# Gated cross-attention with a routed expert layer: per-head keys, values and queries in place of merged key and value maps

### What is the reference?

```python
xn = layernorm(x)                                    # 4 x 1024 x 256
q = (xn @ W_q).reshape(4, 1024, 8, 64)
k = (ctx @ W_k).reshape(4, 154, 8, 64)               # ctx: 4 x 154 x 192
v = (ctx @ W_v).reshape(4, 154, 8, 64)
sim = where(mask, einsum('bihd,bjhd->bhij', q, k) / 8, -max)
att = einsum('bhij,bjhd->bihd', softmax(sim), v).reshape(4, 1024, 512)
x = x + tanh(g_xattn) * (att @ W_o + b_o)

h = layernorm(x).reshape(4096, 256)
scores = sigmoid(h @ gate_w.T)                       # 4096 x 32
sc = scores + e_bias
# 8 groups of 4 experts: score of a group = sum of its 2 largest sc; the best 4 groups stay,
# sc of the others becomes 0; of what stays the 6 largest are the token's experts
w = 2.5 * scores[chosen] / sum(scores[chosen])
moe = sum over chosen e of w_e * (relu(h @ up_e.T)**2 @ down_e.T)     # inner width 128
shared = relu(h @ shared_up.T)**2 @ shared_down.T                     # inner width 512
x = x + tanh(g_ffn) * (moe + shared)
```

### Which lines change?

Keys, values and queries are now computed for themselves. Scores are products of 64 rows (half of TensorE's rows), two heads after each other on the two halves, on top of a row product in bfloat16 that adds the mask. The value product writes each head's output, transposed, into half of the partitions, two heads on the two halves, and a product with the output weights follows. Two more copies by ScalarE (queries and head outputs) come with each tile. The transposes of a tile's probabilities come two tiles after its scores, and the output weights three tiles after. The router finds the chosen groups and experts by replacing maxima and comparing; slots come from the largest of masked keys. A seventh shared block moves in front of the expert pairs, the scatters start one tile later, and the expert weights are loaded in other pieces.

```diff
--- before.py
+++ after.py
@@ -28,24 +28,32 @@
-BANK_H = (3, 3, 2)
-BANK_0 = (0, 3, 6)
-MAP_HEADS = ([(0, 0), (2, 0), (4, 0)], [(1, 0), (3, 0), (5, 0)], [(6, 0), (6, 1)], [(7, 0), (7, 1)],
-             [(0, 1), (2, 1), (4, 1)], [(1, 1), (3, 1), (5, 1)])
+BANK_H = (3, 2, 3)
+BANK_0 = (0, 3, 5)
+CHUNK_AT = [DH * sum(len(CHUNK_HEADS[i]) for i in range(c)) for c in range(NCH + 1)]
+V_GROUPS = ((0, 4), (4, 8), (8, 10))
+V_SIZE = CHUNK_AT[NCH]
+V_AT = NT * D
+K_AT = V_AT + NB * V_SIZE
+PROB_AT = K_AT + MC * NB * J
+Q_AT = PROB_AT + NCH * P
+FIRST_Q = 15
+HEAD_ORDER = ((0, 0), (1, 1), (0, 1), (1, 2), (2, 2), (3, 3), (2, 3), (3, 4), (4, 4), (5, 6), (4, 5), (5, 7), (4, 6),
+              (6, 7), (7, 8), (6, 8), (7, 9))
-GAP = 6
+GAP = 7
...
-            for i, (a, b, tiles) in enumerate(((0, EARLY_1, 16), (EARLY_1, EARLY_2, 24), (EARLY_2, NE, 32))):
-                sp.wait_ge(s_av, tiles)
-                sp.dma_start(w_exp[:, a:b, :], w_moe[:, a:b, :]).then_inc(s_we[i], 16)
+            sp.wait_ge(s_xb, 4)
+            for i in range(2):
+                sp.wait_ge(s_xn1, NT // 2 * (i + 1))
+                sp.dma_start(w_exp[:, 8 * i:8 * i + 8, :], w_moe[:, 8 * i:8 * i + 8, :]).then_inc(s_we[i], 16)
+            sp.wait_ge(s_av, NT)
+            sp.dma_start(w_exp[:, 16:NE, :], w_moe[:, 16:NE, :]).then_inc(s_we[2], 16)
 
             sp.wait_ge(s_end, 1)
...
-            for T in range(NT + 10):
-                if T >= 10:
-                    scatter(T - 10)
+                    ).then_inc(s_sca[b % 3], 16)
+
+            for T in range(NT + 11):
+                if T >= 11:
+                    scatter(T - 11)
...
+            def save_q(T):
+                act.wait_ge(s_qp, T + 1)
+                A.activation(q_t[:, :, :].rearrange("p m n -> p (m n)"), ps[:, 6, :], ACT.Copy).then_inc(s_q, 1)
+
...
+            def save_heads(T):
+                act.wait_ge(s_hp, T + 1)
+                A.activation(att_t, ps[:, 7, :], ACT.Copy).then_inc(s_at, 1)
 
             def hidden(i, s):
...
-            for T in range(NT + 1):
-                if T % 4 == 3 and T >= 7:
-                    logits_exp((T - 7) // 4)
+            for T in range(NT + 3):
+                if T >= 3:
+                    save_heads(T - 3)
                 if T + 1 < NT:
                     save_x1t(T + 1)
-                if T >= 1:
-                    save_prob_t(T - 1, 0)
-                    save_prob_t(T - 1, 1)
-                    save_prob_t(T - 1, 2)
+                if 2 <= T < NT + 2:
+                    save_prob_t(T - 2, 0)
                 if T < NT:
-                    for q in range(3):
-                        exps(T, q)
-                if T % 4 == 2 and T >= 6:
-                    save_x2t((T - 6) // 4, 0)
-                    save_x2t((T - 6) // 4, 1)
+                    exps(T, 0)
+                if 2 <= T < NT + 2:
+                    save_prob_t(T - 2, 1)
+                    save_prob_t(T - 2, 2)
+                if T < NT:
+                    exps(T, 1)
+                if T % 4 == 0 and T >= 8:
+                    logits_exp((T - 8) // 4)
+                if T + 1 < NT:
+                    save_q(T + 1)
+                if T < NT:
+                    exps(T, 2)
+                if T % 4 == 3 and T >= 7:
+                    save_x2t((T - 7) // 4, 0)
+                    save_x2t((T - 7) // 4, 1)
...
+                V.tensor_tensor(group_2[:, :, 0:NG], first, other, ALU.add)
+                dve.drain()
+
+            def router_select(b):
                 for i in range(TB):
-                    V.max(best[:, i, :], first[:, i, :])
+                    V.max(best[:, i, :], group_2[:, i, :])
+                dve.drain()
+                V.memset(best[:, :, TOPG:8], -BIG)
                 dve.drain()
                 for i in range(TB):
-                    V.max_index(best_i[:, i, :], best[:, i, :], first[:, i, :])
-                dve.drain()
-                V.tensor_copy(best_f[:], best_i[:])
-                dve.drain()
-                V.tensor_tensor(hot_g[:], iota_e[:, 0:NG].unsqueeze(1).unsqueeze(1).broadcast_to([P, TB, TOPG, NG]),
-                                best_f[:, :, 0:TOPG].unsqueeze(3).broadcast_to([P, TB, TOPG, NG]), ALU.is_equal)
-                dve.drain()
-                V.tensor_reduce(chosen, hot_g[:].rearrange("p t k g -> p t g k"), op=ALU.max, axis=AX_X)
-                dve.drain()
-                V.tensor_tensor(masked[:].rearrange("p t (g e) -> p t g e", g=NG),
+                    V.match_replace(group_r[:, i, :], best[:, i, :], group_2[:, i, :], -2.0e38)
+                dve.drain()
+                V.tensor_tensor(chosen, group_r[:, :, 0:NG], group_2[:, :, 0:NG], ALU.not_equal)
+                dve.drain()
+                V.tensor_tensor(masked[:, :, 0:NE].rearrange("p t (g e) -> p t g e", g=NG),
                                 biased[:].rearrange("p t (g e) -> p t g e", g=NG),
                                 chosen.unsqueeze(3).broadcast_to([P, TB, NG, GE]), ALU.mult)
                 dve.drain()
-                V.tensor_scalar(masked[:], masked[:], 0.0, None, ALU.add)
-                dve.drain()
-
...
+            def queries(T):
+                pe.wait_ge(s_x1t, T + 1)
+                for m in range(MC):
+                    for c in range(KC):
+                        ins = M(ps[:, 6, m * P:(m + 1) * P], wq[:, c, m * P:(m + 1) * P], x1t[:, c, :],
+                                start=c == 0, stop=c == KC - 1, skip_group_check=True)
+                ins.then_inc(s_qp, 1)
...
+
+            for g, (kind, b, n) in enumerate(groups):
+                bank = RING_BANKS[g % 7]
+                if g >= 7:
+                    pe.wait_ge((s_ma, s_mv)[(g - 7) % 2], saved((g - 7) % 2, g - 7))
+                if kind == "k":
+                    for c in range(2):
+                        ins = M(ps[:, bank, 0:2 * J], wk[:, c, n * P:(n + 1) * P], ctx_w[:, c, 2 * b:2 * b + 2, P:P + J],
+                                start=c == 0, stop=c == 1)
+                else:
+                    base = CHUNK_AT[V_GROUPS[n][0]]
+                    for ch in range(*V_GROUPS[n]):
+                        for i, h in enumerate(CHUNK_HEADS[ch]):
+                            at = CHUNK_AT[ch] - base + i * DH
+                            win = P + ch * P - h * J
+                            for c in range(2):
+                                ins = M(ps[:, bank, at:at + DH], ctx_w[:, c, b, win:win + P], wv[:, c, h * DH:(h + 1) * DH],
+                                        start=c == 0, stop=c == 1, skip_group_check=True)
+                ins.then_inc(s_mp, 1)
+                if g == FIRST_Q:
+                    normed_1_t(0)
+                if g == FIRST_Q + 2:
+                    pe.wait_ge(s_wq, 32)
+                    queries(0)
+            normed_1_t(1)
+            pe.wait_ge(s_ma, saved(0, len(groups) - 1))
...
+            def bank_free(T, q):
+                if T >= 1:
+                    pe.wait_ge(s_exp, 3 * T - 2 + q)
+
+            def mask_row(b, q):
+                r = slice(DH, 2 * DH) if q == 2 else slice(0, DH)
+                return M(ps[:, q, 0:BANK_H[q] * J].rearrange("p (h j) -> p h j", j=J), ones_bf[r, :],
+                         mask_bf[r, b:b + 1, :].broadcast_to([DH, BANK_H[q], J]), start=True, stop=False,
+                         skip_group_check=True)
+
+            def head(b, m, half):
+                h = HALVES[m][half]
+                q = 0 if h < BANK_0[1] else 1 if h < BANK_0[2] else 2
+                r = slice(half * DH, (half + 1) * DH)
+                at = (h - BANK_0[q]) * J
+                return M(ps[:, q, at:at + J], q_t[r, m, :], k_all[r, m, b * J:(b + 1) * J], start=False, stop=True,
+                         skip_group_check=True)
+
+            def scores_0(T):
                 b = T // (NT // NB)
-                pe.wait_ge(s_x1t, T + 1)
-                if T % (NT // NB) == 0:
-                    pe.wait_ge(s_mfix, b + 1)
-                for q, nh in enumerate(BANK_H):
-                    if T >= 1:
-                        pe.wait_ge(s_exp, 3 * T - 2 + q)
-                    n = slice(BANK_0[q] * J, (BANK_0[q] + nh) * J)
-                    for c in range(KC):
-                        ins = M(ps[:, q, 0:nh * J], x1t[:, c, :], maps_a[b][:, c, n], start=c == 0, stop=c == KC - 1,
-                                skip_group_check=True)
-                    ins.then_inc(s_sc, 1)
-                    if q == 1 and T % 4 == 3 and T >= 7:
-                        logits((T - 7) // 4)
+                pe.wait_ge(s_q, T + 1)
+                bank_free(T, 0)
+                mask_row(b, 0)
+                bank_free(T, 2)
+                mask_row(b, 2)
+                mask_row(b, 1).then_inc(s_half, 1)
+                for m in range(2):
+                    head(b, m, 0)
+                    head(b, m, 1)
+                pe.wait_ge(s_half, 2 * T + 1)
+                head(b, 2, 0).then_inc(s_sc, 1)
```

(173 more changed lines are left out.)

342 lines of the change are left out of this document (135 added, 207 removed).

### What did one profiled run look like?

How to read it: one execution, slowest core, us unless ns; L and a number is a source line. 1 busy time by engine, 2 the same in 40 slices (tenths; PEclk the granted TensorE clock), 3 DMA queues, 4 the chain that set the end, 5 groups by cost and what they waited for, 6 DMA issues and landing times.

```text
span 848.5 us, 15714 instructions
## 1 busy us (share of the span) xinstructions
PE 794.2 (94%) x4385; PEld 624.7 (74%) x4385; DVE 509.1 (60%) x1582; ACT 375.7 (44%) x1104; POOL 502.8 (59%) x472
## 2 busy tenths in 40 slices
PE   5997999999999999999989999999999999999964
PEld 3874777776767777777656778889998878888853
DVE  2783335768687877877666214344444577766775
ACT  2333444444444444545434225565545554444530
POOL 3221222276878787878667724767767776766770
PEclk9998999999999999999999999999999999999986
DMA  9900000011236223422234745666666899989998
GB/s 305 311 1 1 0 1 1 1 67 61 87 146 245 74 83 116 167 82 81 82 130 162 273 127 156 206 198 208 208 196 203 291 344 351 331 284 293 328 308 302
DMA packets 76565, 144.50 MB, mean 170 GB/s; under 512 B 12609, under 2 KB 57794, under 8 KB 76098
## 3 DMA queue, kind: packets, MB, share of 16 engines
q1 hardware_dynamic: 51040, 63.89, 24.3%
q0 software_dynamic: 19968, 56.52, 18.0%
q10 hardware_dynamic: 5474, 23.09, 8.4%
HBM read 73.72 MB, written 69.73 MB: 169 GB/s over the span
## 4 chain that ended last, share of the span: by engine, by line
PE 82%; POOL 5%; DVE 5%; ACT 3%; issue 3%; DMA 2%; DVEq 1%; POOLq 0%; SPq 0%
PE ps L999 13%; PE ps L1024 13%; PE ps L1193 11%; PE ps L1214 10%; PE ps L1177 5%; PE ps L1086 5%; PE ps L1074 5%; PE ps L1013 4%; POOL token_parts L411 3%; PE ps L974 3%; PE ps L1203 3%; PE ps L947 2%; ACT att L469 2%; PE ps L1104 2%; PE ps L1095 2%
## 5 line engine op out<-in xcount | busy, mean ns | idle before, releaser
L411 POOL DMA_INDIRECT token_parts<-hid,place x224 | 220.6, 985 | 110.0 <-issue 60.6
L398 POOL DMA_INDIRECT routed_rows<-x_n,slots x168 | 169.9, 1011 | 51.1 <-issue 47.6
L999 PE MATMUL ps<-big,x1t 128*128 128x462 f32 (+1 forms) x384 | 143.0, 520 | 2.1 <-ACT att L456 1.7
L1024 PE MATMUL ps<-big,att 128*128 128x256 f32 x640 | 143.4, 379 | 0.0
L391 POOL TENSOR_TENSOR att<-att,rsum 128x1232 f32<-128x1232 f32 x32 | 71.9, 2247 | 112.1 <-DVE rsum L664 111.7
L1024 PEld LDWEIGHTS ps<-big,att 128*128 128x128 f32 x640 | 119.2, 190 | 14.7
L1193 PE MATMUL ps<-big,att 128*128 x896 | 120.8, 278 | 4.6 <-issue 2.0
L1193 PEld LDWEIGHTS ps<-big,att 128*128 128x128 f32 x896 | 110.1, 192 | 13.5 <-issue 12.7
L1214 PE MATMUL ps<-big,att 128*128 x448 | 115.4, 380 | 0.6 <-ACT att L543 0.6
L999 PEld LDWEIGHTS ps<-big,x1t 128*128 128x128 f32 x384 | 72.4, 193 | 58.9 <-issue 52.8
L537 ACT ACTIVATE att<-ps 128x512 f32<-128x512 f32 x112 | 66.9, 597 | 93.7 <-PE ps L1177 93.5
(11 more groups left out here) (196 smaller groups left out, 1089.2 us busy)
## 6 DMA issues: line engine op xcount, KB each, us to landing
mid<-routed_rows SPq DMA_DIRECT2D x224, 138.0 KB
big<-token_parts ACTq DMA_DIRECT2D x19, 768.0 KB
x_n<-token_parts ACTq DMA_DIRECT2D x9, 768.0 KB, 7.3
big<-in_w_moe SPq DMA_DIRECT2D x1, 4864.0 KB, 15.9
routed_rows<-pad_row SPq DMA_DIRECT2D x1, 4416.0 KB
routed_rows<-pad_row SPq DMA_DIRECT2D x32, 138.0 KB
x_all<-in_x SPq DMA_DIRECT2D x4, 1024.0 KB, 13.1
token_parts<-hid,place POOLq DMA_INDIRECT x224
```

The costliest lines, as they stand in the source:

```text
L398: nc.gpsimd.indirect_dma_start(rows, bass.IndirectOffsetOnAxis(ap=slots[:, t, k:k + 1], axis=0), normed(t), None).then_inc(s_sca[b % 2], 16)
L411: nc.gpsimd.indirect_dma_start(parts, bass.IndirectOffsetOnAxis(ap=place[:, p // 2 % 4, p % 2 * 2 + j:p % 2 * 2 + j + 1], axis=0), y_sb[:, ...
L999: ins = M(ps[:, q, 0:nh * J], x1t[:, c, :], maps_a[b][:, c, n], start=c == 0, stop=c == KC - 1, skip_group_check=True)
L1024: ins = M(ps[:, 7, 0:D], prob_t[:, c * P:(c + 1) * P], maps_u[b][:, c, :], start=c == 0, stop=c == NCH - 1)
```

### What were the times without the change?

| stretch of the span, us | what runs | TensorE busy, us | VectorE | ScalarE | GpSimd | granted clock |
|---|---|---|---|---|---|---|
| 20 to 107 | maps, first tiles | 79.39 | 48.40 | 35.16 | 17.06 | 0.96 |
| 130 to 400 | attention tiles and router | 262.74 | 205.18 | 128.76 | 182.09 | 1.00 |
| 400 to 460 | last tiles, shared expert | 56.05 | 39.69 | 22.68 | 42.43 | 0.97 |
| 460 to 505 | shared expert, last scatters | 45.00 | 9.32 | 14.72 | 26.97 | 1.00 |
| 505 to 835 | expert pairs | 308.70 | 188.51 | 160.60 | 220.62 | 0.98 |

### What did the forecast say?

It took TensorE to set the old pace and a ScalarE cycle of about 10.4 us the new tiles'; 18 and 10 us won, 5 and 8 lost, stated as 17 to 20 less, gave 828 us, range 798 to 852.

### What happened to the run time?

The kernel now needs 1.2% more time.

The changed kernel takes 857.85 us (median of 13 runs, 852.99 to 863.99) against 847.84 us for the kernel before in the same series: 1.0118 times as long, with a 95% interval of 1.0087 to 1.0148. It is slower by 10 us, and its runs scatter over 11 us where the kernel before scatters over 5 (845.41 to 850.62). The profiled execution took 853.45 us, span 851.6 us, granted clock 0.976. Other executions of it whose mean granted clock was 0.964 to 0.968 took 858.91 to 863.99 us.

What follows compares the result with a forecast made beforehand.

Steps and rivals of the forecast that it cites:

- loop through ScalarE: Attention tiles: ScalarE's exponentials and copies, with TensorE's products between them, form a cycle of about 10.4 us a tile.
- hides most of the blocks' extra products: Attention tiles: ScalarE's cycle of about 10.4 us also covers most extra block products, so tiles stay near 10.4 us.
- start -18: Before the first scores: key products of 8.3 us and value products of 15 to 29 put them near 50, 18 less.
- tiles -10: Attention tiles: each stays near 10.4 us, against 43.6 for four tiles before, winning roughly 10 us.
- lag +5: Attention tiles: the two tiles by which outputs come later give back about 5 us.
- seventh shared block +8: Around the expert pairs: the moved block costs up to 13.8 us before them, returns about 5 there; 8 lost.
- Less TensorE work in a tile: Attention tiles: TensorE's products and transposes add up to about 9.1 us a tile instead of 10.24.
- handovers in ScalarE's ring: Attention tiles, strongest way to slower: ScalarE's cycle stretches to 11.6 us, 32 tiles lose some 38, about 866; slower 0.15.

### Why was the prediction wrong?

The forecast was 828 us, faster, in a range of 798 to 852; the kernel takes 857.85 us, slower. The main cause: the change cut TensorE's work in four attention tiles from 42.3 to 39.1 us, but TensorE now waits for VectorE's router twice in every four tiles (about 2.3 us for the selected experts, 1.5 us for the normalised rows), and its granted clock falls to half behind some of these waits. With only these two groups of products moved one step back in TensorE's list, and ScalarE's copies of one of them with it, the kernel took 828.57 us, 0.9765 of the kernel before. That is 29 us less by the medians, and 23.7 us between the two profiled executions, 23.4 of them between the third tile's scores and the last tile's output: more than the whole slowdown of 10 us.

The step that failed is the price of the router in the tiles. The forecast said that a loop through ScalarE (its exponentials, then TensorE's next products, then ScalarE's copies and exponentials again) takes 10.4 us a tile, which "also hides most of the blocks' extra products" and so put waits for VectorE's router at nothing. The forecast's own terms (start -18, tiles -10, lag +5, seventh shared block +8) add up to -15 us, and not to the 17 to 20 that it stated; the profiled executions show -19.5, -0.8, +14.1 and +9.3 (the last with the router work below in it). The two terms that missed by 9 us each, the tiles and their end, stand where TensorE waits for VectorE. That the kernel with both product groups moved takes the 828 us of the forecast is luck: the forecast was for another order of TensorE's list.

- **Less TensorE work in a tile: right.** The forecast built a tile of about 9.1 us from half-array pairs for scores and head outputs. The head outputs were put at 2.2 us and took 2.11 (34 instructions); the queries, put at 1.73, took 1.78. A plain tile took 9.64 us (from the transposes at 199.49 to those at 209.13), in which TensorE waited 0.30 us.
- **The loop through ScalarE, 10.4 us a tile: too long.** The forecast charged 0.6 us for each head's exponentials by adding two busy times, that of the activation and that of reading its accumulator. They overlap. ScalarE in order of time after the change:

```profile
200.88 0.39 ACT L456 ACTIVATE big<-ps,nmax 128x154 f32<-128x154 f32 x1
201.15 0.21 ACT L456 ACTIVATION_READ_ACCUMULATOR big<-ps,nmax 128x1 f32 x1
201.25 0.40 ACT L456 ACTIVATE big<-ps,nmax 128x154 f32<-128x154 f32 x1
```

  One head starts 0.37 us after the other (200.88 to 201.25), so the five heads in the loop cost 1.2 us less than forecast. The 0.30 us that TensorE waited in the plain tile were for these exponentials: the loop does close a plain tile, but at 9.64 us. This error alone would have made the kernel faster than forecast.
- **"Hides most of the blocks' extra products": wrong, and the step that failed.** The forecast treated the router of every four tiles as products alone. But the output weights of a tile now come three tiles late and in the middle of a tile; the residual sum and the router pieces come behind them, and TensorE asks for their results at the end of that same tile. One such tile, with the output weights (L1054) on TensorE and the chain to the selection on VectorE, which fits no more:

```profile
227.37 2.00 PE L1054 MATMUL ps<-hid,big 128*128 128x256 f32 x8
...
228.47 2.24 POOL L385 TENSOR_TENSOR att<-att,rsum 128x1232 f32<-128x1232 f32 x1 [3.50 <-DVE rsum L665]
228.80 2.06 DVE L636 TENSOR_SCALAR x_n<-big,mv,rstd 128x256 f32<-128x256 f32 x1
...
231.71 0.41 DVE L670 TENSOR_TENSOR x_all<-ps,x_all 128x256 f32<-128x256 f32 x1
...
232.81 0.36 DVE L722 MAX8 best<-group 128x8 f32<-128x12 f32 x4
...
236.63 0.29 DVE L745 TENSOR_TENSOR sel<-masked_r,masked 128x128 bf16<-128x128 f32 x1
```

  From the residual sum to the selection it takes 5.2 us (231.71 to 236.92), while TensorE was done with the tile's other work at about 234.7. The tiles, forecast at 10 us less in all, gave 0.8 us. The sum itself starts 2.3 us after the output weights are done, because VectorE is still busy: its normalisation of a coming input takes 2.06 us here and 0.41 where GpSimd does not normalise at the same time. By that I estimate that up to 1.65 us of a wait came from this meeting, which stood in all ten tiles that end in such a wait between 130 and 370 us. The kernel before has such meetings too (2.04 us from 207.29), and no run removed them, so their share is not shown.
- **The range ended at 852, and the route to slower was named as handovers in ScalarE's ring.** Slower came by VectorE instead, and partly by the clock: the groups of four tiles with a fall took 1.6 to 1.9 us longer. With only the products that rank the chosen experts moved back the kernel took 849.77 us, and TensorE waited 10.7 instead of 7.2 us for the normalised rows; both places had to go.
- **The start, 18 us less: right in sum.** The third tile's scores start 19.5 us earlier. The parts were off: the first scores came at 57.4 and not near 50 us, and the first two tiles, which need no output yet, gave the rest. The value products have only 64 columns and still took 15.13/136 = 0.111 us an instruction, so 30 us and not 15 to 29. The Trainium skill (TensorE: Matmul & The Clock Gate, "LDWEIGHTS (loading the stationary operand)") puts a weight load at its columns divided by 1.2, in nanoseconds, by which I estimate 107 ns for 128 columns. The trace's 0.111 us is near it, so the load and not the product may have been the price; no run here changed the load alone.
- **The two tiles of lag, 5 us: too small.** From the last tile's scores to its output it took 22.1 us before and 36.2 after, 14.1 more; 5.4 of it are two waits for VectorE, 2.85 us for the normalised rows and 2.56 for a selection, and 1.8 are a piece of the shared expert that came behind that output before. With both groups of products moved it took 30.8 us.
- **The seventh shared block, 8 us lost: size too large.** It costs 13.8 us ahead of the pairs, and with it put back between them the stretch from the first pair on was 7.8 us longer, so 6.0 us were lost by the traces. That kernel took 853.93 us, 3.9 less by the medians.
- **Not in the sum at all:** 6 us of router work for the seventh block (the tokens' places at their experts and their weights) now stand ahead of the last block's normalisation on VectorE. With the order turned back the kernel took 853.84 us, 4.0 less by the medians, and TensorE's wait there fell from 11.78 to 6.01 us.

The sum of the profiled executions closes: -19.5 - 0.8 + 14.1 + 20.5 - 11.2 = +3.1 us. The medians differ by 10, since the profiled execution after was 4.4 us below its median and the one before 2.5 above. The executions after differ by the clock: 857.85 us came with a mean granted clock of 0.970 and 853.45 with 0.976. Two more kernels with the same instructions up to the last tile's scores (one with the seventh shared block put back, one with the last router pieces in their former order) show it in the tiles: TensorE stood still equally long, but its clock fell five and six times instead of twice, and 29 tiles took 317.7 and 320.8 us instead of 311.8. With both product groups moved the clock fell once in these tiles, TensorE stood still for 14 us, they took 293.8 us, and the executions stayed within 3.6 us.

### What carries over to other kernels?

Work taken from the busiest engine is only worth what the other engines' lists let it give, as here, where TensorE had 3 us less to do in each group of four tiles and 29 tiles became 0.8 us shorter. When a stage is put off by a tile, look for each engine that produces late and for the place in the busy engine's list that asks for it, and give that place a whole stage of slack. Move all places that wait for one chain together, since moving one can hand the wait on to the next. And price a loop on an engine from start to start of its instructions, because the mean durations of two groups can overlap.

### What did the runs show of the hardware?

- Waits of 2.06 to 2.95 us of TensorE were followed by the lower level of its granted clock in some cases (at 237 and 326 us of the change as made, after 2.26 and 2.62 us; at 300 us with the ranks alone moved, after 2.06) and not in others (in the change as made at 282 us, after the same 2.26 us as at 237, and at 105 us after 2.95). Executions with the same instructions had two, five and six such falls in 29 tiles, which took 311.8, 317.7 and 320.8 us.
- With 128-column weights, fp32 products of 64 columns cost 0.111 us an instruction, as much as the 0.108 of products with 128 columns; two column halves with 64-column weights got 0.062 (2.11 us for 34), and eight heads' scores on two row halves ran their first 12 instructions in 1.00 us.
- The normalisation of a tile's input on VectorE takes 0.40 or 0.41 us alone. Where it starts during the normalisation of probabilities on GpSimd (2.24 to 2.26 us), it ends 0.14 us or more behind that, however early it began: 2.05 us from 205.79, 1.47 from 195.49 and 0.77 from 173.50, with GpSimd's ending at 207.70, 196.80 and 174.11. The Trainium skill (SBUF — State Buffer, "SBUF: two separate sides") calls the port pair that these two engines share an exclusive lock: of GpSimd's instructions and some kinds of VectorE's, the one that starts first has it for its whole length. The times agree with it, but no run here removed the meeting.
